# Last attention layer: row scaling on ScalarE, residual on GpSimd, statistics inside a tile's pair of VectorE operations, softmax bound per tile

### What does this kernel compute?

```python
def _L3_gnn_ref(h, adj_matrix, W, a):
    Wh = jnp.einsum('bnf,fo->bno', h, W)
    s1, s2 = Wh @ a[:Fout, 0], Wh @ a[Fout:, 0]
    e = s1[:, :, None] + s2[:, None, :]
    e = jnp.where(e >= 0, e, 0.2 * e)
    e = jnp.where(adj_matrix[None] == 0, -jnp.inf, e)
    attention = jax.nn.softmax(e, axis=-1)
    return jnp.einsum('bij,bjo->bio', attention, Wh)
...
x = _layernorm(x + _L3_gnn_ref(x, adj, L3_gnn_W, L3_gnn_a), axis=-1)
```

### What does the change do?

Only the last layer. Row scaling moves to ScalarE: four ACT.Copy with a scale for each row, out of PSUM, in steps 1 and 4, after that step's exponential. The residual is then added by GpSimd in one 128x512 operation in place, in steps 3 and 6. VectorE's statistics stand in steps 4 and 7, between the mask of tile r and the minimum of tile r-1, and wait for the residual. GpSimd makes the bound for each tile, after its U, in two one-column operations. The logarithm and exponential of the norm stand in steps 3 and 6 ahead of the softmax exponential. The transposes of the result (now a function, `back`) stand ahead of the value products of their step, and those of the column sums one step earlier. The first layer's order stays.

```diff
--- before.py
+++ after.py
@@ -193,7 +193,7 @@
             return sems
 
         A0 = att_semaphores("l0", "scores_done ht_ps hi_ok lo_ok")
-        A3 = att_semaphores("l3", "mask_done xt_ps xt_ok u_ok sb_ps")
+        A3 = att_semaphores("l3", "mask_done xt_ps xt_ok u_ok sb_ps res_ok")
         A3["out_ok"] = [sem(f"l3_out_ok{i}") for i in range(2)]
 
         block = ctx.enter_context(nc.Block())
@@ -255,9 +255,10 @@
 
 
 
+        RES_AT = (3, 6)
         BACK_AT = {0: (1, 5), 3: (1, 4)}
-        Y_AT = {0: (2, 6), 3: (3,6)}
-        LN_EXP_AT = {0: (3, 6), 3: (2,5)}
+        Y_AT = {0: (2, 6), 3: (4, 7)}
+        LN_EXP_AT = {0: (3, 6), 3: (3, 6)}
         REFINE_AT = {0: (5, 7), 3: (5,7)}
         NORM_AT = {0: (5, 7), 3: (5,7)}
 
@@ -276,6 +277,26 @@
                     nc.tensor.matmul(o, hi[:, cs], lo[:, cc], start=False, stop=False)
                     mm = nc.tensor.matmul(o, lo[:, cs], hi[:, cc], start=False, stop=True)
                 mm.then_inc(A["scores_done"], 1)
+
+            def back(k, r):
+
+                b = k.b
+                h = BACK_AT[L].index(r)
+                half_no = b * 2 - 2 + h
+                pe.wait_ge(A["ot_done"], half_no + 1)
+                if r == 1 and k.nxt:
+                    pe.wait_ge(A["hn_ok"] if L == 0 else A["xt_ok"], b * 2 + 2 if L == 0 else b * 2 + 3)
+                elif r == 1 and k.index == B - 1:
+                    if L == 0:
+                        pe.wait_ge(A["hn_ok"], B * 2)
+                elif k.nxt:
+                    pe.wait_ge(h32_ok if L == 0 else A["hn_ok"], b * 2 + 4 if L == 0 else b * 3 + 4)
+                else:
+                    pe.wait_ge(A["y0_ok"], half_no)
+                for t in range(HT):
+                    tr = nc.tensor.transpose(psB[:, t * P:(t + 1) * P],
+                                             OT[:, h, t * P:(t + 1) * P], ident[:])
+                tr.then_inc(A["back_done"], 1)
 
             def body(k, steps=range(NT)):
                 b, p = k.b, k.p
@@ -310,6 +331,9 @@
                                 tr = nc.tensor.transpose(psT[half][:, m * P:(m + 1) * P],
                                                          T[:, tile % 4, blk * P:(blk + 1) * P], ident[:])
                             tr.then_inc(A["tr_done"], 1)
+
+                    if L == 3 and r in BACK_AT[L] and k.prev:
+                        back(k, r)
 
                     if (k.prev and r <= 4) or (k.cur and r >= 5):
                         j = (r - 1) % 4
@@ -345,7 +369,7 @@
                                 pe.wait_ge(A["mask_done"], b * NT)
                             for h in range(2):
                                 values_and_scores(psS[1 - p][:, h * HN:(h + 1) * HN], range(3 * h, 3 * h + 3))
-                        if r == 6:
+                        if r == 5:
 
                             pe.wait_ge(A["hn_ok"], b * 3 + 6)
                             for t in range(NT):
@@ -353,23 +377,8 @@
                                                          scol[:, 1 - p, t, 2:3].broadcast_to([P, P]), ident[:])
                             tr.then_inc(A["sb_ps"], 1)
 
-                    if r in BACK_AT[L] and k.prev:
...
+                    if L == 0 and r in BACK_AT[L] and k.prev:
+                        back(k, r)
                     if not k.nxt:
                         continue
                     if L == 3 and r in (0, 2):
@@ -458,9 +467,9 @@
 
             def exponentials(b, p, r):
 
-                if L == 3 and r % 2 == 0:
-                    act.wait_ge(A["nm_ok"], b * HT + r // 2 + 1)
-                act.wait_ge(A["w_done"] if L == 3 else A["nm_ok"], b * NT + r + 1)
+                if L == 3:
+                    act.wait_ge(A["w_done"], b * NT + r + 1)
+                act.wait_ge(A["nm_ok"], b * NT + r + 1)
                 i = p * NT + r
                 nc.scalar.activation(T[:, r % 4, :], T[:, r % 4, :], ACT.Exp, bias=negmax[:, i:i + 1],
                                      scale=-1.0 if L == 3 else 1.0,
@@ -494,9 +503,22 @@
                             act.wait_ge(A["tr_done"], s * 2 - 1 + half)
                             nc.scalar.copy(PT[:, hq, half * HT:(half + 1) * HT, j * P:(j + 1) * P],
                                            v4(psT[half][:])).then_inc(A["pt_done"], 1)
+                    if L == 3 and k.prev and r in LN_EXP_AT[L]:
+                        ln_exp(b, r)
                     if k.cur and with_exp:
                         exponentials(b, p, r)
-                    if k.prev and r in LN_EXP_AT[L]:
+                    if L == 3 and k.prev and r in BACK_AT[L]:
+                        h = BACK_AT[L].index(r)
+                        act.wait_ge(A["back_done"], b * 2 - 1 + h)
+                        if h == 0:
+                            act.wait_ge(A["rs_ok"], b)
+                        act.wait_ge(A["out_ok"][h], b * 16)
+                        alone(act)
+                        for t in range(HT):
+                            y = nc.scalar.activation(Y[:, h, t, :], psB[:, t * P:(t + 1) * P], ACT.Copy,
+                                                     scale=rsum[:, h * HT + t:h * HT + t + 1])
+                        y.then_inc(A["y0_ok"], 1)
+                    if L == 0 and k.prev and r in LN_EXP_AT[L]:
                         ln_exp(b, r)
 
                     if k.prev and r in (0, 4 if L == 0 else 3):
@@ -536,6 +558,33 @@
 
         def att_dve(dve, L, A):
             xT, hN, T, U, PT, OT, Y = REG[L]
+
+            def finish(k, r):
+
+                b = k.b
+                h = Y_AT[L].index(r)
+                half_no = b * 2 - 2 + h
+                if L == 0:
+                    dve.wait_ge(A["back_done"], half_no + 1)
+                    if h == 0:
+                        dve.wait_ge(A["rs_ok"], b)
+                        dve.wait_ge(xr_in, b * 16)
+                    alone(dve)
+                    for t in range(HT):
+                        y = nc.vector.scalar_tensor_tensor(Y[:, h, t, :], psB[:, t * P:(t + 1) * P],
+                                                           rsum[:, h * HT + t:h * HT + t + 1],
+                                                           xrow(b - 1, h * HT + t), ALU.mult, ALU.add)
+                    y.then_inc(A["y0_ok"], 1)
+                    dve.wait_ge(A["y0_ok"], half_no + 1)
+                else:
+                    dve.wait_ge(A["res_ok"], half_no + 1)
+                for t in range(HT):
+                    nc.vector.bn_stats(stats[:, h, t, :], Y[:, h, t, :]).then_inc(A["bn_done"], 1)
+                dve.wait_ge(A["bn_done"], half_no * HT + HT)
+                alone(dve)
+                for t in range(HT):
+                    m = nc.vector.bn_aggr(mv[:, h, t, :], stats[:, h, t, :])
+                m.then_inc(A["mv_ok"], 1)
 
             def body(k, steps=range(NT)):
                 b, p = k.b, k.p
@@ -577,6 +626,8 @@
 
                         nc.vector.tensor_tensor_reduce(t_now, psS[p][:], G[:, r, :], 1.0, CLAMP, ALU.add, ALU.min,
                                                        small[:, 0, r:r + 1]).then_inc(A["mask_done"], 1)
+                    if L == 3 and k.prev and r in Y_AT[L]:
+                        finish(k, r)
                     if L == 3 and (k.cur and r >= 1 or k.prev and r == 0):
 
                         q, rl = (p, r - 1) if r else (1 - p, NT - 1)
@@ -593,31 +644,8 @@
                     if k.prev and r == 1:
                         dve.wait_ge(A["exp_done"], b * NT)
                         nc.vector.reciprocal(rsum[:], sums[:, (1 - p) * NT:(2 - p) * NT]).then_inc(A["rs_ok"], 1)
-                    if k.prev and r in Y_AT[L]:
...
+                    if L == 0 and k.prev and r in Y_AT[L]:
+                        finish(k, r)
                     if k.prev and r in REFINE_AT[L]:
                         h = REFINE_AT[L].index(r)
                         half_no = b * 2 - 2 + h
@@ -841,18 +869,22 @@
                         if k.prev or r >= 2:
                             pool.wait_ge(A3["w_done"], s - 1)
                         alone(pool)
-                        if r % 2:
-                            pair, turn, i = slice(r - 1, r + 1), k.b * HT + r // 2 + 1, k.p * NT + r
-                            nc.gpsimd.tensor_tensor(small[:, 1, pair], small[:, 0, pair], scol[:, k.p, pair, 0],
-                                                    ALU.add).then_inc(A3["zero_done"], 1)
-                            pool.wait_ge(A3["zero_done"], turn)
-                            alone(pool)
-                            for j in range(2):
-                                nm = nc.gpsimd.tensor_scalar(negmax[:, i - 1 + j:i + j], small[:, 1, r - 1 + j:r + j],
-                                                             0.2, small[:, 1, r - 1 + j:r + j], ALU.mult, ALU.min)
-                            nm.then_inc(A3["nm_ok"], 1)
                         nc.gpsimd.tensor_scalar(U[:, r % 2, :], T[:, r % 4, :], 0.2, scol[:, k.p, r, 1:2],
```

(14 more changed lines are left out.)

### What did one profiled run look like?

How to read it: one execution, slowest core, us unless ns; L and a number is a source line. 1 busy time by engine, 2 the same in 40 slices (tenths; PEclk the granted TensorE clock), 3 DMA queues, 4 the chain that set the end, 5 groups by cost and what they waited for, 6 DMA issues and landing times.

```text
span 831.9 us, 12623 instructions
## 1 busy us (share of the span) xinstructions
PE 747.3 (90%) x3370; PEld 507.7 (61%) x3370; DVE 622.3 (75%) x1630; ACT 547.1 (66%) x1147; POOL 257.2 (31%) x385
## 2 busy tenths in 40 slices
PE   5899999999999999997958899996798898889874
PEld 2666666766666658885425577585665565556542
DVE  2777787877769865776778786538798898898973
ACT  6977686776867765665818724712786786777661
POOL 0110000000000000002015622824567767867761
PEclk9999999999999999998978999999799999999998
DMA  8431011020000000000000000100001011100000
GB/s 311 179 126 51 2 51 32 18 76 0 0 0 0 1 1 0 0 1 0 0 0 1 1 0 1 51 26 0 2 25 52 27 38 38 50 13 13 25 26 25
DMA packets 22967, 26.35 MB, mean 32 GB/s; under 512 B 1168, under 2 KB 18832, under 8 KB 22928
## 3 DMA queue, kind: packets, MB, share of 16 engines
q1 hardware_dynamic: 22928, 25.90, 9.2%
HBM read 17.50 MB, written 4.19 MB: 26 GB/s over the span
## 4 chain that ended last, share of the span: by engine, by line
PE 23%; DVE 20%; issue 10%; ACT 5%; POOL 5%; DVEq 0%; POOLq 0%; ACTq 0%
PE psS L892 7%; PE psS L975 5%; DVE arena L578 4%; DVE arena L584 4%; PE psS L921 4%; DVE arena L609 2%; ACT H L1077 2%; PE psO L329 2%; DVE stats L615 2%; POOL arena L864 1%; POOL small L846 1%; POOL arena L854 1%; ACT arena L1079 1%; PE psT L902 1%; POOL negmax L851 1%
## 5 line engine op out<-in xcount | busy, mean ns | idle before, releaser
L329 PE MATMUL psO<-arena 128*128 128x512 f32 x512 | 240.9, 597 | 0.8 <-ACT arena L506 0.8
L495 ACT COPY arena<-psT 128x512 f32<-128x512 f32 x256 | 137.9, 591 | 88.2 <-PE psT L310 87.4
L465 ACT ACTIVATE arena<-arena,negmax 128x1024 f32<-128x1024 f32 x128 | 148.6, 1161 | 44.5 <-POOL negmax L851 37.9
L310 PE MATMUL psT<-ident,arena 128*128 128x128 f32 x1024 | 137.4, 278 | 36.8 <-ACT arena L465 26.0
L310 PEld LDWEIGHTS psT<-ident,arena 128*128 128x128 f32 x1024 | 117.1, 142 | 69.7 <-issue 43.1
L329 PEld LDWEIGHTS psO<-arena 128*128 128x128 f32 x512 | 88.6, 191 | 68.7 <-issue 68.6
L584 DVE SCALAR_TENSOR_TENSOR arena<-arena 128x1024 f32<-128x1024 f32 x64 | 89.3, 1395 | 10.9 <-POOL arena L854 10.9
L773 POOL TENSOR_SCALAR negmax<-rowmax 128x1 f32<-128x1 f32 x64 | 12.4, 194 | 266.1 <-DVE rowmax L570 266.1
L564 DVE SCALAR_TENSOR_TENSOR arena<-psS,G 128x1024 f32<-128x1024 f32 x64 | 77.8, 1216 | 20.4 <-PE psS L277 19.7
L854 POOL TENSOR_SCALAR arena<-arena 128x1024 f32<-128x1024 f32 x64 | 79.1, 1238 | 40.2 <-DVE small L578 40.2
L570 DVE CUSTOM_DVE_ANT_0 arena<-psS,arena 128x1024 f32<-128x1024 f32 x64 | 78.4, 1224 | 11.2 <-DVE arena L564 8.6
(11 more groups left out here) (160 smaller groups left out, 1125.4 us busy)
## 6 DMA issues: line engine op xcount, KB each, us to landing
arena<-xt_dram SPq DMA_DIRECT2D x8, 512.0 KB, 3.6
X<-adj_dram SPq DMA_DIRECT2D x4, 1024.0 KB, 10.3
X<-adjt_dram SPq DMA_DIRECT2D x4, 1024.0 KB, 10.8
X<-x_dram SPq DMA_DIRECT2D x8, 512.0 KB, 4.1
arena<-X SPq DMA_DIRECT2D x8, 512.0 KB, 2.9
out_dram<-arena SPq DMA_DIRECT2D x16, 256.0 KB, 2.3
wl2S<-wl_dram SPq DMA_DIRECT2D x1, 192.0 KB, 9.1
w1tS<-w1t_dram SPq DMA_DIRECT2D x1, 128.0 KB, 11.0
```

The source lines that it names most:

```text
L310: tr = nc.tensor.transpose(psT[half][:, m * P:(m + 1) * P], T[:, tile % 4, blk * P:(blk + 1) * P], ident[:])
L329: mm = nc.tensor.matmul(psO[:], hN[:, q, m, 0:C], PT[:, hq, m, :], start=(m == 0), stop=(m == NT - 1))
L465: nc.scalar.activation(T[:, r % 4, :], T[:, r % 4, :], ACT.Exp, bias=negmax[:, i:i + 1], scale=-1.0 if L == 3 else 1.0, accum_out=sums[:, ...
L495: nc.scalar.copy(PT[:, hq, half * HT:(half + 1) * HT, j * P:(j + 1) * P], v4(psT[half][:])).then_inc(A["pt_done"], 1)
```

### How fast was the old version?

| | |
|---|---|
| median of 3 runs | 833.87 us (833.19 to 835.13) |
| profiled execution: its own time, its span | 833.68 us, 831.9 us |
| last layer | from about 590 us to the end |
| one batch of it in the steady state (690.40 to 719.00) | 28.60 us |
| busy in that batch | PE 26.09, DVE 25.25, ACT 21.75, POOL 20.82 us |
| granted TensorE clock in it | 1.00 |
| DVE's wait in L584 for U (L854), 662 to 776 us, four batches | 5.2 us, 8 times |
| DVE's wait in L609 for PE's transposes (L370), the same stretch | 1.5 us, 4 times |
| chain of waits from 560 us on, by line | L578 12.2%, L584 12.1%, L609 5.4%, L329 5.1%, L615 4.3%, L864 4.0%, L846 3.9%, L854 3.8% |

### Did it help?

Run time went up by 0.63%.

The changed kernel takes 839.57 us (median of 4 runs, 838.66 to 840.57) against 834.41 us of the kernel before: ratio 1.0063, 95% interval 1.0049 to 1.0077, so 5.2 us slower. The profiled execution took 838.66 us with a span of 836.5 us.

A forecast was written before the change was run, and what follows sets the result against it. VectorE, busy 25.25 of 28.6 us a batch, was taken to set the pace together with GpSimd. 833.9 + 7 for seven batches - 2 given back + 1.6 at the end made 840.5 us, range 829 to 848.

The forecast's parts named there:

- The wait for the residual: Last layer, ahead of the statistics: GpSimd's U, bound and residual take 3.0 us against a 1.3 us mask; VectorE idles 3.4 us a batch.
- What goes from VectorE: Row operations, 2 x 1.12 us, and about 0.4 of transpose waits leave VectorE each batch, 2.6 us; ScalarE gets 3.0 more.
- The bound: GpSimd's bound for each tile: a part left over behind each minimum adds about 0.2 us a batch.
- The next U under the statistics: GpSimd gets its next U done while VectorE makes the statistics, which gives some 2 us back in all.
- net of 0.7 us a batch: Steady batches of the last layer: 1.0 us a batch net loss, 7 us over seven, less some 2 us given back.
- The end of the kernel: After the last batch: scaling 0.4 us longer (4 x 0.376 against 1.12) and the residual 1.19 more, 1.6 us together.
- Turns at SBUF: GpSimd operations can't run beside VectorE's minimum: a two-column one begun 0.29 us into it took 1.04 us and ended with it.

### Why the prediction came out close, and which of its terms were off

**The main cause.** The kernel got 5.2 us slower (839.57 against 834.41) because VectorE, which sets the pace, has to wait for a residual that GpSimd reaches late: about 2.25 us in front of the statistics, twice a batch, 4.5 us a batch (18.0 us over four). That is more than what was taken from VectorE, 2.24 us of row operations and 0.4 of waits a batch. With only the row operation (scaling and residual in one) put back on VectorE the kernel took 824.07 us, 15.5 us less than the changed one and 10 us less than the kernel before (ratio 0.9888). With only GpSimd's residual put ahead of the tile's bound instead of behind it, the wait was 11.8 us over four batches and the kernel took 833.84 us. With only the residual moved to VectorE, the scaling left on ScalarE, it took 828.24 us.

The parts in a row, each by its ratio to the kernel before in its own round, times 834.1 us, the median of the kernel before over 19 runs. By the ratios the first two figures of the paragraph above, 15.5 and 10, are 14.6 and 9.3.

| kernel | ratio | us | step |
|---|---|---|---|
| before | 1 | 834.1 | |
| with the bound for each tile | 1.0009 | 834.9 | +0.8 |
| and the earlier transposes (of the result and of the column sums) | 0.9915 | 827.0 | -7.8 |
| and the statistics between mask and minimum, the norm's logarithm with them | 0.9888 | 824.8 | -2.2 |
| and the scaling on ScalarE, the residual on VectorE | 0.9927 | 828.0 | +3.3 |
| and the residual on GpSimd (the change) | 1.0063 | 839.4 | +11.3 |

The change is a gain of 9.3 us and a loss of 14.6 us; its outcome shows neither. The profiled executions, one of each kernel, give the same picture without the part ahead of the last layer: from the last layer's first mask to the end the steps are +0.5, -8.1, -3.1, +3.6 and +10.8 us. Of the 14.4 us of the last two, 9.0 lie in six batches and 5.4 in the last batch and the end.

**The wait for the residual.** The prediction said that U, the tile's bound and the residual stand in a row on GpSimd from the start of the mask, 3.0 us against 1.3, so that VectorE idles 1.7 us twice a batch, 3.4 us. The mechanism is right. The term was too small: measured 4.5 us a batch. From the start of the mask (729.62) to the statistics (733.02) it is 3.4 us: U starts 0.22 us late, behind a bound operation that the last minimum had held; the bound takes 0.29 + 0.20 + 0.30 = 0.8 us, not 0.7; the residual takes 1.28 us, not 1.19. The mask with its read took 1.22 us, not 1.3. The longer residual is a fixed part that halving the 2.373 us of a 128x1024 addition lost: with 1.268 us, the median of the sixteen residuals, 512 columns more take 2.373 - 1.268 = 1.1 us, 2.16 ns each. The Trainium skill, "GPSIMD Engine Reference", section "3.1 Elementwise — side-by-side cycle accounting", has a measured 2.6 cycles or so an element for a two-input addition; at the 1.2 GHz that it counts with this is 2.17 ns, an estimate. By that slope the trace agrees.

**What goes from VectorE.** The prediction took 2.24 us of operations and 0.4 of waits off each batch. That was right: the row operations are gone, and the wait for the transposes (1.5 us over four batches) with them; VectorE's busy time fell from 26.3 to 23.9 us a batch. ScalarE was to get 3.0 us a batch and got 2.0: four row operations take 1.15 us there, not 1.5.

**The bound.** It was said to cost about 0.2 us a batch. In the changed kernel it is a gain: with the bound made in pairs again the kernel took 842.94 us, 3.4 us more, and a batch 0.8 us more. Its second operation is indeed held behind the minimum (0.743 us in the mean, 0.30 free), but it holds up U less than a pair's bound ahead of U does: over four batches VectorE waits 1.1 us for U, with the bound in pairs 2.8. Alone in the kernel before it moved nothing (ratio 1.0009). There VectorE waited 4.9 us over four batches instead of 1.5 for transposes, and U held two of the norm's refinement steps, 1.5 us a batch.

**The next U under the statistics.** The prediction gave some 2 us back for it. With the statistics moved between mask and minimum (the norm's logarithm and exponential one step later with them), all else equal, the kernel was 2.2 us faster (ratios 0.9915 and 0.9888, whose intervals overlap) and a batch took 28.32 us instead of 28.60. The size agrees.

**The transposes.** The prediction gave them no term. Added to the bound for each tile they are worth 7.8 us; by the table, if the steps simply add, the change without them would take about 847 us, at the upper edge of the range. The prediction's net of 0.7 us a batch (1.0 less what is given back) against the measured 0.75 was right by luck, by two errors that cancel: the hop (scaling on ScalarE, residual on GpSimd) costs 1.5 us a batch, not about 0.7 to 1.0, and about 0.75 is given back, by the transposes most of all, as the kernel with the row operation on VectorE shows (28.32 us a batch, 29.07 before).

**The end of the kernel.** Forecast: 1.6 us longer. In the last half, the way from the first scaled row to the first statistic is 1.16 us before (823.03 to 824.19) and 2.62 after (826.09 to 828.71): 1.46 us longer. ScalarE's four row operations take 1.14 us, as VectorE's did, not 1.5; the residual's 1.26 us and 0.2 us of handing over are the whole of it. First before, then after:

```profile
823.03 1.13 DVE L609 SCALAR_TENSOR_TENSOR arena<-psB,rsum,X 128x128 f32<-128x128 f32 x4 [1.50 <-PE psB L370]
...
824.19 0.87 DVE L615 BATCH_NORM_STATS2 stats<-arena 128x6 f32<-128x128 f32 x4
```

```profile
826.09 1.14 ACT L518 ACTIVATE arena<-psB,rsum 128x128 f32<-128x128 f32 x4 [0.85 <-PE psB L297]
827.42 1.26 POOL L886 TENSOR_TENSOR arena<-arena,X 128x512 f32<-128x512 f32 x1 [2.01 <-ACT arena L518]
828.71 0.87 DVE L582 BATCH_NORM_STATS2 stats<-arena 128x6 f32<-128x128 f32 x4 [5.25 <-POOL arena L886]
```

The last batch and the end together grew by 1.9 us. Here too the change hides a gain: with the row operation on VectorE they are 51.95 us long, 57.39 in the changed kernel and 55.48 before. A part is TensorE's clock. In the changed kernel TensorE waited 3.0 us in its last batch, in the one before 2.4, and after that the clock granted to it fell to 0.53 (812 to 814 us) and 0.50 (808 to 810 us), the lower of its two levels, 1.2 GHz; four value products took 3.40 and 3.54 us instead of 1.88. With the row operation on VectorE it waited 1.4 us at most in the last batch, no stretch there shows less than 1.00, and the way from the reciprocal of the sums to the last scaled rows is 12.55 us instead of 13.84. The first batch, which got 2.8 us shorter, had no term: before, the first mask of the second batch waited 2.6 us for the transposes of the column sums; with the bound for each tile alone, these transposes unmoved, that wait is gone and the batch is already 2.5 us shorter.

**Turns at SBUF.** The prediction built on GpSimd and the minimum taking turns. The changed kernel shows it again, in both directions: a one-column operation takes 0.30 us free and 1.00 to 1.21 beside a minimum, and in the kernel with the residual ahead of the bound a minimum (1.26 to 1.28 us free) took 1.59 us behind a U. Beside masks and row operations, which read one operand from PSUM, a U takes its 1.12 us. The Trainium skill, "SBUF — State Buffer", section "Who interferes with whom", says that a VectorE instruction with two SBUF inputs contends with a GpSimd instruction that reads SBUF, and that whichever issues first makes the other wait; the trace agrees with the rule for minimum and mask.

**What stays open.** What the scaling alone costs of the 3.3 us that it and the separate addition cost together: in the trace minima took 0.4 us a batch longer and the wait for the norm's exponential 0.3, and no run divides the rest. How the 7.8 us divide between the result's transposes and those of the column sums: no run separates them, but in the steady state VectorE's waits name only the result's (4.9 us over four batches, none once they were moved). And whether the 2.2 us of the statistics' place are more than noise: the batch lengths say so, from one execution each.

### What carries over to other kernels?

Work taken off the busiest engine is a gain only if its result comes back before that engine needs it: here 2.24 us of VectorE's work a batch were traded for 4.5 us of waiting. Count what stands ahead of the moved operation on its new engine, in that engine's program order; putting the residual two small operations earlier on GpSimd gave 5.7 us. And take a bundle of edits apart even when its sum is as forecast: this one held 9 us of gain.

### What did the runs show of the hardware?

An addition on VectorE holds GpSimd as a minimum does: beside the 128x512 addition (0.69 us) a one-column GpSimd operation took 0.84 us instead of 0.29. Operations of four columns are held too: one of VectorE's norm refinement steps took 0.89 us beside a U, where it takes 0.16 free.
